# A graph layer with quantile aggregation on one core: index bound in a register, top tile's signs moved before folding, variance on ScalarE, and the last sort's back batches together

## The chip, the cores and the metric

The kernel runs on one core of a Trainium2 chip. The core has five engines, each with a queue of its own that it works off in order: TensorE (PE, matmuls), VectorE (DVE), ScalarE (ACT), GpSimd (POOL) and SyncE (SP, which here only issues DMAs). They wait for each other through semaphores. The metric is the device time of one execution in microseconds (us), the median of several runs.

## The reference

For each of 8 batches of 1024 nodes with 64 channels: layer norm and ReLU give `h`; the adjacency matrix is thinned ("dilated") for nodes with more than 10 neighbours; each node gets a weighted sum of three interpolated quantiles, per channel, over its neighbours; then two small matrix products with a ReLU between, and the input is added back.

```python
h = relu((x - mean) / sqrt(var + 1e-5))              # x: (8, 1024, 64)
adj_ = where(eye, 1.0, adj); nb = (adj_ > 0) & ~eye  # adj: (8, 1024, 1024), 0 or 1
m = nb.sum(-1); rank = cumsum(nb, -1) - 1
skip = where(m > 10, (m + 1) // 2, 1)
removed = nb & ((skip > 1) & mask)[..., None] & ((rank + 1) % skip[..., None] == 0)
adj_d = where(removed | removed.T, 0.0, adj_)
sv = sort(where(adj_d > 0, h[neighbour], big), axis=neighbours)
agg = sum(wt * interpolate(sv, tau * (count - 1))
          for tau, wt in ((.25, .25), (.5, .5), (.75, .25)))
out = x + (relu((h + agg) @ W1 + b1) @ W2 + b2) * mask[..., None]
```

The sort is over the few neighbours that a node has, not over 1024 columns.

## The kernel before, in words

A batch is 8 tiles of 128 nodes (T = 8, P = 128). The work is a list of steps, written out by hand, that every engine walks through in the same order: list 0, 1, 2, 3, sort 0, list 4, 5, sort 1, list 6, 7, sort 2, sort 3. A "list" step finds the neighbours of one batch; a "sort" step takes a group of two batches, (0,1), (2,3), (4,5), (6,7), and also finishes the two batches of the group before. After the steps batches 6 and 7 are finished.

**A list step.** ScalarE turns rows of the adjacency matrix into signs (`sign`, L951; 12 tiles are kept in `signs`), with row sums in `acc`. TensorE "folds" each sign tile: four quarters of 256 columns are weighted by powers of two (`eyes`) and added to a row of keys, so that one 256-wide PSUM row holds four columns in each number (`fold_pair`, two tiles a time, alternating between PSUM banks 0 and 1). VectorE takes the eight largest of each row (`top_entries`, L623 and L624), which frees the bank, and unfolds them into column numbers. Nodes are ordered by degree: TensorE counts (`count_degrees`), VectorE builds the one-hot permutation in fp16 (`make_hot`, L587, eight operations of 128x1024 into the single tile `onehot`). The nodes with the highest degree form the top tile, which needs 16 entries in place of 8. For it `top_hot` (L645) holds the first 128 columns of `onehot`, times each of the four powers of two, and `fold_top` (L1169) permutes and folds in one go with 32 matmuls of 256 columns. TensorE then moves the records to their sorted places (`move_rows` L1194, `move_low` L1207); ScalarE rounds a residue for that (`mid_part` L983), which VectorE needs for `h_low` (L655). VectorE ends the list with a long chain of small operations on the top tile (`list_top` from L665, `list_sorted`) and writes the index list `nidx` (L735). In between VectorE computes the next batch's mean and variance (`statistics`, L573 to L578, into `less_mean` and `var`); ScalarE takes the root (`normalise`, L962), VectorE the reciprocal (`scale_and_shift`, L583), and ScalarE normalises (L966) and issues two DMAs that store the rows.

**Gathers.** GpSimd waits for `nidx` and issues 344 indirect DMAs (`gather`, L533), each of 128 rows of `h`, into the "wires" of the sort. Each has a bound on its indices.

**A sort step.** Ranks of nodes are put in six classes by their number of neighbours (14, 7, 5, 3, 4 and 2 slots, in the order in which they are taken). VectorE runs a sorting network over each class (`sort_class`, L768 minima and L777 maxima), ScalarE multiplies the sorted wires by quantile weights (`weigh`, L1024), TensorE adds them up (`sum_class`, L1229), and after classes 2 and 5 the sums of eight tiles are full and are split into three bf16 parts by ScalarE (`split_sums`, L1040), with TensorE subtracting in between (L1236). In the same step the batches of the group before are finished: before class 0 the first one, before class 1 the second one. `back_order` on VectorE writes the one-hot tile once more, now for the way back; `whole_batch` on TensorE turns the sums back to node order in four quarters (L1250, L1254, L1257) and applies the two matrices (L1269 to L1277); `half_out` on ScalarE copies between them (L1059, L1066, L1075).

Since there is one `onehot` tile, whoever writes it waits for its last user (`hot_user_done`): after a list for the moves, after a finished batch for its fourth turned quarter, as in

```python
                eng.wait_ge(turned, quarter_no(b, FOLD - 1) + 1)
```

A batch can be turned only when all parts of its group are split (`pe.wait_ge(part_out, 3 * chunks_through[g])`).

Of the kernel before, what the change touches and what calls it, by code (L numbers as in the profile page):

```python
# [70 lines left out]
def quantile_gnn(nc, x, adj, nodemask, W1, b1, W2, b2, out):  # L71
# [93 lines left out]
    with ctx:  # L165
# [11 lines left out]
        top_hot = sb("top_hot", [P, FOLD, T, P], FP16)  # L177
# [81 lines left out]
        root = sb("root", [P, 1], FP32)  # L259

# [56 lines left out]
        top_hot_ready = sem("top_hot_ready")  # L317
# [11 lines left out]
        var_ready = sem("var_ready")  # L329
# [77 lines left out]
        def quarters_before_group(g):  # L407
            return FOLD * sum(len(GROUPS[j]) for j in range(g))

# [69 lines left out]
        def _(pool):  # L479
# [47 lines left out]

            def gather(g, k, i):
                r0, nt, slots, _ = CLASSES[k]
                b = GROUPS[g][i]  # L530
                for r in range(nt):
                    for s in range(slots):
# [4 lines left out]
                            bounds_check=N, oob_is_err=False).then_inc(gathered[g, k], 16)  # L537
# [16 lines left out]
        def _(dve):  # L554
# [14 lines left out]
            def statistics(b):  # L569
                dve.wait_ge(x_in, 16 if b == 0 else 32)  # L570
                cut = slice(b * T, (b + 1) * T)
                xb = xh[:, cut, :]
                step(nc.vector.tensor_reduce(less_mean[:, cut], xb, axis=AX.X, op=ALU.add))  # L573
                step(nc.vector.tensor_scalar(less_mean[:, cut], less_mean[:, cut], -1.0 / C, None, ALU.mult))
                step(nc.vector.tensor_tensor(xc[:, :, :], xb, over(less_mean[:, cut], [P, T, C]), ALU.add))
                step(nc.vector.tensor_tensor(xc[:, :, :], xc[:, :, :], xc[:, :, :], ALU.mult))
                step(nc.vector.tensor_reduce(var[:, cut], xc[:, :, :], axis=AX.X, op=ALU.add))
                note(nc.vector.tensor_scalar(var[:, cut], var[:, cut], 1.0 / C, 1e-5, ALU.mult, ALU.add), var_ready)  # L578
# [23 lines left out]
            def list_rows(b):  # L602
# [31 lines left out]
                for t in range(T):  # L634
                    hot = make_hot(use, t, posd[:, t:t + 1])
# [7 lines left out]
                dve.wait_ge(*hot)  # L643
                for q in range(FOLD):
                    note(nc.vector.tensor_scalar(top_hot[:, q, :, :], onehot[:, :, 0:P], float(512 << q), None,  # L645
                                                 ALU.mult), top_hot_ready)
# [254 lines left out]
            note(nc.vector.memset(root[:, :], 1.0), below_made)  # L901
            note(nc.vector.memset(padrow[:, :], BIG), pads_made)
# [9 lines left out]
            for kind, i in STEPS:  # L912
# [13 lines left out]
                for k in range(NK):  # L926
                    if k < len(back):
                        back_order(back[k])
# [16 lines left out]
        def _(act):  # L945
            def sign(t):
                c = t // CH
                act.wait_ge(adj_in[c % NRING], 16 * (c // NRING + 1))
                if t >= NSIGN:
                    act.wait_ge(folded, unit_no((t - NSIGN) // T, PAIRS) + 1)  # L950
# [8 lines left out]
            def normalise(b):  # L959
                cut = slice(b * T, (b + 1) * T)  # L960
                act.wait_ge(var_ready, b + 1)
                act.activation(var[:, cut], var[:, cut], ACT.Sqrt).then_inc(std_ready, 1)  # L962
# [22 lines left out]
            def sorted_records(b):  # L985
                act.wait_ge(rec_moved, b + 1)
                act.activation(srec[:, b, :, :].rearrange("p (a r) w -> p a r w", a=2),  # L987
                               moved_ps[:, :, :, 0:R_H], ACT.Copy).then_inc(srec_in, 1)

# [95 lines left out]
            act.wait_ge(below_made, 2)  # L1085
# [6 lines left out]
            for kind, i in STEPS:  # L1092
                if kind == "list":
                    signs_of(i + 1, 0, 3)
                    mid_part(i)
# [19 lines left out]
                for k in range(NK):  # L1115
                    if k < len(back):
                        half_out(back[k], 0)
                        half_out(back[k], 1)
# [28 lines left out]
        def _(pe):  # L1147
# [13 lines left out]

            def fold_top(b):
                u = unit_no(b, PAIRS)
                pe.wait_ge(fold_free, u - 1)
                pe.wait_ge(top_hot_ready, FOLD * (b + 1))
                nc.tensor.matmul(fold_ps[:, u % 2, 0, :], ones_h[0:2, :], key_rows[:, :], start=True, stop=False)
                for t in range(T):
                    for q in range(FOLD):
                        last = nc.tensor.matmul(fold_ps[:, u % 2, 0, :], top_hot[:, q, t, :],  # L1169
                                                signs[:, (b * T + t) % NSIGN, q * NF:(q + 1) * NF],  # L1170
                                                start=False, stop=(t, q) == (T - 1, FOLD - 1))
# [229 lines left out]
```

## Time and profile before

| | us |
|---|---|
| median of 3 runs (583.83 to 584.32) | 583.84 |
| the profiled execution, its own time | 588.19 |
| its span, from the first instruction to the last | 586.5 |

| engine | busy us | share of the span | instructions |
|---|---|---|---|
| TensorE, matmuls | 427.7 | 73% | 3523 |
| VectorE | 449.2 | 77% | 1803 |
| ScalarE | 278.0 | 47% | 842 |
| GpSimd | 377.1 | 64% | 389 |

"Busy" is the time in which an instruction of the engine runs; an engine that is not busy waits, and a view of the waits says for whom. The granted clock is TensorE's: it is given as a share of 2.4 GHz and stands at that or at 1.2 GHz, 0.787 in the mean of this execution. In the rows below, PE is TensorE, DVE is VectorE, ACT is ScalarE and POOL is GpSimd, "POOLq" is GpSimd's sequencer, and L with a number is a line of the kernel.

### The profile page before, as it was taken

The numbers are of one execution on the slowest core, as the hardware profiler recorded it, in microseconds if no ns is written. First come the engines' busy times: TensorE is split into PE (matmuls) and PEld (weight loads), VectorE is DVE, ScalarE is ACT, GpSimd is POOL, SyncE is SP. The second block draws the span as 40 slices with busy tenths as digits, with TensorE's granted clock in tenths as the row PEclk, the third lists the DMA queues.
The fourth block names the chain that finished last, engine by engine and source line by source line (L and its number), as shares of the span: only waits on it lengthen the run. The fifth ranks groups of instructions, "written<-read, shape, count | busy, mean of one in ns | idle before, by whom it ended". The sixth has DMA issues, their size and how long they took to land.

```text
span 586.5 us, 10949 instructions
## 1 busy us (share of the span) xinstructions
PE 427.7 (73%) x3523; PEld 303.9 (52%) x3523; DVE 449.2 (77%) x1803; ACT 278.0 (47%) x842; POOL 377.1 (64%) x389
## 2 busy tenths in 40 slices
PE   3486969680064877839898767839798699987995
PEld 1273737370052554627675446536576467755674
DVE  3689998999999399999996189799999978842100
ACT  5566373734065725452527635212536826376332
POOL 5005777777777777777777787777777777740000
PEclk9997867686565877768777879687787787976978
DMA  8975975786114466672122361321412151112002
GB/s 276 272 285 147 142 240 170 193 144 208 25 22 25 23 170 203 185 196 55 25 24 22 27 203 27 60 53 33 23 26 25 21 99 24 25 20 53 20 0 40
DMA packets 56962, 56.20 MB, mean 96 GB/s; under 512 B 41284, under 2 KB 43204, under 8 KB 56900
## 3 DMA queue, kind: packets, MB, share of 16 engines
q1 hardware_dynamic: 12612, 35.77, 17.9%
q0 software_dynamic: 11008, 11.29, 17.0%
q10 hardware_dynamic: 33280, 8.39, 6.6%
q8 instruction: 30, 0.49, 0.3%
q14 instruction: 32, 0.26, 0.2%
HBM read 49.13 MB, written 6.29 MB: 95 GB/s over the span
## 4 chain that ended last, share of the span: by engine, by line
DVE 44%; PE 39%; ACT 8%; issue 4%; DMA 3%; SPq 2%; ACTq 0%; DVEq 0%
PE ps L1229 9%; DVE arena L768 8%; DVE arena L777 7%; PE ps L1250 5%; ACT arena L1024 5%; PE ps L1254 5%; DVE onehot L587 5%; PE ps L1169 4%; DMA adj_ring<-in_adj 3%; PE ps L1277 3%; PE ps L1269 3%; PE ps L1270 3%; PE ps L1257 2%; ACT parts L1040 2%; PE ps L1275 2%
## 5 line engine op out<-in xcount | busy, mean ns | idle before, releaser
L533 POOL DMA_INDIRECT arena<-table,nidx x344 | 369.2, 1073 | 144.4 <-issue 104.5
L1229 PE MATMUL ps<-arena,ident 128*128 128x128 f32 (+1 forms) x280 | 80.1, 460 | 59.0 <-ACT arena L1024 58.9
L768 DVE TENSOR_TENSOR arena<-arena 128x128 f32<-128x128 f32 (+1 forms) x416 | 110.4, 310 | 15.3 <-DMA arena<-table,nidx 9.7
L777 DVE TENSOR_TENSOR arena<-arena 128x128 f32<-128x128 f32 (+1 forms) x392 | 103.5, 306 | 1.2
L1229 PEld LDWEIGHTS ps<-arena,ident 128*128 128x128 f32 x280 | 60.6, 282 | 77.5 <-issue 44.5
L1024 ACT ACTIVATE arena<-arena,wgt 128x64 f32<-128x64 f32 x352 | 85.3, 336 | 30.7 <-DVE arena L777 30.7
L951 ACT ACTIVATE signs<-adj_ring,below 128x1024 f16<-128x1024 f32 x64 | 73.1, 1149 | 12.1 <-DMA adj_ring<-in_adj 11.4
L1250 PE MATMUL ps<-onehot,parts 128*128 128x256 f16 x256 | 42.0, 319 | 13.8 <-issue 9.9
L1157 PE MATMUL ps<-signs,eyes 128*128 128x256 f16 x256 | 50.9, 336 | 0.0
L1059 ACT ACTIVATE o_sb<-ps 128x256 f32<-128x256 f32 x32 | 12.3, 383 | 79.7 <-PE ps L1257 79.7
L587 DVE TENSOR_SCALAR onehot<-descend,srec 128x1024 f16<-128x1024 f16 x64 | 26.2, 479 | 29.4 <-PE ps L1257 29.4
L1169 PE MATMUL ps<-signs,top_hot 128*128 128x256 f16 x256 | 45.0, 358 | 0.0
L1254 PE MATMUL ps<-onehot,parts 128*64 128x256 f16 x256 | 40.3, 310 | 0.0
L1250 PEld LDWEIGHTS ps<-onehot,parts 128*128 128x128 bf16 x256 | 27.2, 114 | 23.4 <-issue 17.8
L1169 PEld LDWEIGHTS ps<-signs,top_hot 128*128 128x128 f16 x256 | 32.0, 128 | 12.6 <-issue 1.8
L1254 PEld LDWEIGHTS ps<-onehot,parts 128*64 128x64 bf16 x256 | 29.0, 124 | 10.3 <-issue 8.5
L1207 PE MATMUL ps<-h_low,onehot 128*128 128x64 bf16 x1024 | 31.7, 194 | 2.7 <-ACT srec L987 2.7
L966 ACT ACTIVATE xh<-xh,shift,scale 128x64 f32<-128x64 f32 x64 | 22.1, 427 | 24.0 <-DVE shift L584 24.0
L1207 PEld LDWEIGHTS ps<-h_low,onehot 128*128 128x128 f16 x1024 | 30.7, 99 | 3.7 <-ACT srec L987 3.7
L623 DVE MAX8 ent<-ps 128x8 f32<-128x256 f32 x32 | 13.4, 420 | 23.3 <-PE ps L1157 23.3
L987 ACT ACTIVATE srec<-ps 128x88 f32<-128x88 f32 x8 | 1.9, 243 | 61.3 <-PE ps L1194 61.3
L1157 PEld LDWEIGHTS ps<-signs,eyes 128*128 128x128 f16 x256 | 23.2, 111 | 15.0 <-issue 6.3
(161 smaller groups left out, 621.3 us busy)
## 6 DMA issues: line engine op xcount, KB each, us to landing
adj_ring<-in_adj SPq DMA_DIRECT2D x64, 512.0 KB, 5.2
arena<-table,nidx POOLq DMA_INDIRECT x344, 2.8
table<-xh ACTq DMA_DIRECT2D x8, 256.0 KB, 2.7
h_rows<-xh ACTq DMA_DIRECT2D x8, 256.0 KB, 3.4
xr<-in_x ACTq DMA_DIRECT2D x8, 256.0 KB, 3.8
out<-yb ACTq DMA_DIRECT2D x8, 256.0 KB, 3.9
xh<-in_x SPq DMA_DIRECT2D x1, 256.0 KB, 3.0
table<-padrow SPq DMA_DIRECT2D x8, 0.2 KB
```

What stands on the lines that cost most here:

```text
L533: pool.indirect_dma_start(out=wires(g, k)[:, s, r * len(GROUPS[g]) + i, :], out_offset=None, in_=tables[b][:, :], in_offset=bass.IndirectO ...
L587: return note(nc.vector.tensor_scalar(onehot[:, t, :], descend[:, :], scalar, None, ALU.is_equal), hot_ready)
L768: mins.append(note(nc.vector.tensor_tensor(G[:, mn, :, :], G[:, sa, :, :], G[:, sb_, :, :], ALU.min)))
L777: last = note(nc.vector.tensor_tensor(G[:, mx, :, :], G[:, sa, :, :], G[:, sb_, :, :], ALU.max), sorted_ready if (depth, j) == ends else None)
L951: act.activation(signs[:, t % NSIGN, :], adj_ring[:, c % NRING, t % CH, :], ACT.Sign, bias=below[:, 0:1], accum_out=acc[:, t:t + 1]).then_ ...
L1024: last = act.activation(col, col, ACT.Copy, scale=wgt[:, b % NB, r0 + t, r:r + 1])
L1157: last = nc.tensor.matmul(fold_ps[:, u % 2, s, :], eyes[:, q, :], signs[:, t % NSIGN, q * NF:(q + 1) * NF], start=False, stop=q == FOLD - 1)
L1169: last = nc.tensor.matmul(fold_ps[:, u % 2, 0, :], top_hot[:, q, t, :], signs[:, (b * T + t) % NSIGN, q * NF:(q + 1) * NF], start=False, s ...
L1207: last = nc.tensor.matmul(moved_ps[:, r // 4, r % 4, R_H:RW], onehot[:, t, r * P:(r + 1) * P], h_low[:, s, t, part, :], start=False, stop= ...
L1229: last = nc.tensor.matmul(bank[:, fill:fill + n, :], ident[:, :], G[:, where[r], :, :], start=first and r == 0, stop=False, skip_group_che ...
L1250: nc.tensor.matmul(bank[:, 0:NF], parts[:, where[r], 0:2 * C], onehot[:, r, cols], start=r == 0, stop=r == T - 1)
L1254: nc.tensor.matmul(low, parts[:, where[r], 2 * C:3 * C], onehot[:, r, cols], start=r == 0, stop=False, skip_group_check=True)
```

## The change

Five edits, in one diff.

- The bound of the gathers' indices is put in a register of GpSimd once; before, it was given as a number with every gather.
- The top tile's signs are permuted as they are, by 16 matmuls of 512 columns with `onehot` itself (`move_top`), copied from PSUM to `top_sign` by ScalarE in two halves (`top_signs`, placed ahead of `mid_part`), and then folded like any tile by four matmuls (`fold_top`). `top_hot` and its four VectorE operations are gone. ScalarE's signs of the next batch wait for the move in place of the fold.
- The variance is computed by ScalarE: VectorE keeps the mean, ScalarE squares the eight tiles with the mean as bias and adds up along the row, waits for the squares, and takes the root with 1/C and 1e-5 as scale and bias.
- In the last sort step both back batches are finished before class 0 (`finished_before`); in the other steps one before class 0 and one before class 1 as before.
- A wait for `fold_free` ahead of `tell_all` is dropped, which the order of the new steps makes needless.

The diff, without the declarations of tiles and semaphores:

```diff
+        def finished_before(g, k):
+            back = GROUPS[g - 1] if g >= 1 else []
+            if g == len(GROUPS) - 1:
+                return back if k == 0 else []
+            return back[k:k + 1]
...
+            last_row = pool.alloc_register("last_row")
+            pool.reg_mov(last_row, N)
...
-                            bounds_check=N, oob_is_err=False).then_inc(gathered[g, k], 16)
+                            bounds_check=last_row, oob_is_err=False).then_inc(gathered[g, k], 16)
...
-                step(nc.vector.tensor_scalar(less_mean[:, cut], less_mean[:, cut], -1.0 / C, None, ALU.mult))
-                step(nc.vector.tensor_tensor(xc[:, :, :], xb, over(less_mean[:, cut], [P, T, C]), ALU.add))
-                step(nc.vector.tensor_tensor(xc[:, :, :], xc[:, :, :], xc[:, :, :], ALU.mult))
-                step(nc.vector.tensor_reduce(var[:, cut], xc[:, :, :], axis=AX.X, op=ALU.add))
-                note(nc.vector.tensor_scalar(var[:, cut], var[:, cut], 1.0 / C, 1e-5, ALU.mult, ALU.add), var_ready)
+                note(nc.vector.tensor_scalar(less_mean[:, cut], less_mean[:, cut], -1.0 / C, None, ALU.mult), mean_ready)
...
-                dve.wait_ge(*hot)
-                for q in range(FOLD):
-                    note(nc.vector.tensor_scalar(top_hot[:, q, :, :], onehot[:, :, 0:P], float(512 << q), None,
-                                                 ALU.mult), top_hot_ready)
...
                 for k in range(NK):
-                    if k < len(back):
-                        back_order(back[k])
+                    for b in finished_before(i, k):
+                        back_order(b)
                     sort_class(i, k)
...
                 if t >= NSIGN:
-                    act.wait_ge(folded, unit_no((t - NSIGN) // T, PAIRS) + 1)
+                    act.wait_ge(top_moved, 2 * ((t - NSIGN) // T + 1))
...
-                act.wait_ge(var_ready, b + 1)
-                act.activation(var[:, cut], var[:, cut], ACT.Sqrt).then_inc(std_ready, 1)
+                act.wait_ge(mean_ready, b + 1)
+                for t in range(b * T, (b + 1) * T):
+                    act.activation(xc[:, t % T, :], xh[:, t, :], ACT.Square, bias=less_mean[:, t:t + 1],
+                                   accum_out=var[:, t:t + 1]).then_inc(squared, 1)
+                act.wait_ge(squared, (b + 1) * T)
+                act.activation(var[:, cut], var[:, cut], ACT.Sqrt, bias=small[:, 0:1],
+                               scale=1.0 / C).then_inc(std_ready, 1)
...
+            def top_signs(b):
+                for half in range(2):
+                    act.wait_ge(top_moved, 2 * b + half + 1)
+                    act.activation(top_sign[:, half * 512:(half + 1) * 512], ps[:, half, :],
+                                   ACT.Copy).then_inc(top_in, 1)
...
                     signs_of(i + 1, 0, 3)
+                    top_signs(i)
                     mid_part(i)
...
                 for k in range(NK):
-                    if k < len(back):
-                        half_out(back[k], 0)
-                        half_out(back[k], 1)
+                    for b in finished_before(i, k):
+                        half_out(b, 0)
+                        half_out(b, 1)
                     weigh(i, k)
...
+            def move_top(b):
+                use = use_of["list", b]
+                for half in range(2):
+                    pe.wait_ge(fold_free, unit_no(b, PAIRS - 2 + half) + 1)
+                    for t in range(T):
+                        pe.wait_ge(hot_ready, T * use + t + 1)
+                        last = nc.tensor.matmul(ps[:, half, :], onehot[:, t, 0:P],
+                                                signs[:, (b * T + t) % NSIGN, half * 512:(half + 1) * 512],
+                                                start=t == 0, stop=t == T - 1)
+                    last.then_inc(top_moved, 1)
             def fold_top(b):
-                pe.wait_ge(fold_free, u - 1)
-                pe.wait_ge(top_hot_ready, FOLD * (b + 1))
+                pe.wait_ge(top_in, 2 * (b + 1))
                 nc.tensor.matmul(fold_ps[:, u % 2, 0, :], ones_h[0:2, :], key_rows[:, :], start=True, stop=False)
-                for t in range(T):
-                    for q in range(FOLD):
-                        last = nc.tensor.matmul(fold_ps[:, u % 2, 0, :], top_hot[:, q, t, :],
-                                                signs[:, (b * T + t) % NSIGN, q * NF:(q + 1) * NF],
-                                                start=False, stop=(t, q) == (T - 1, FOLD - 1))
+                for q in range(FOLD):
+                    last = nc.tensor.matmul(fold_ps[:, u % 2, 0, :], eyes[:, q, :], top_sign[:, q * NF:(q + 1) * NF],
+                                            start=False, stop=q == FOLD - 1)
...
                     for pair in range(PAIRS // 2, PAIRS):
                         fold_pair(i, pair)
+                    move_top(i)
                     fold_top(i)
...
                 for k in range(NK):
-                    if k < len(back):
-                        whole_batch(back[k])
+                    for b in finished_before(i, k):
+                        whole_batch(b)
```

## Rows read from the trace of the kernel before

**Rows 1.** The page's part 4: shares of the chain that ended last.

```profile
DVE 44%; PE 39%; ACT 8%; issue 4%; DMA 3%; SPq 2%; ACTq 0%; DVEq 0%
```

**Rows 2.** Line 533: duration ns min/median/max, then first and last start.

```profile
L533 POOLq MOVE  x344: 29/29/29, 47.9 to 504.9; - x172
L533 POOL DMA_INDIRECT arena<-table,nidx x344: 992/1000/2444, 48.7 to 521.4; - x172
```

**Rows 3.** Timeline of GpSimd near its end: start, length, ..., [idle before <-releaser].

```profile
518.76 1.00 POOL L533 DMA_INDIRECT arena<-table,nidx  x1 [0.30 <-issue]
```

**Rows 4.** Timeline of VectorE in the last sort step.

```profile
452.44 3.25 DVE L587 TENSOR_SCALAR onehot<-descend,srec 128x1024 f16<-128x1024 f16 x8
...
479.48 0.49 DVE L777 TENSOR_TENSOR arena<-arena 128x128 f32<-128x128 f32 x2
486.16 3.37 DVE L587 TENSOR_SCALAR onehot<-descend,srec 128x1024 f16<-128x1024 f16 x8 [6.19 <-PE ps L1257]
...
506.77 0.42 DVE L777 TENSOR_TENSOR arena<-arena 128x256 f32<-128x256 f32 x1
...
526.48 0.29 DVE L777 TENSOR_TENSOR arena<-arena 128x128 f32<-128x128 f32 x1
```

**Rows 5.** Waits of VectorE: us in total, times, longest.

```profile
DVE arena L768 <- DMA arena<-table,nidx: 9.7, 3, 6.5
```

**Rows 6.** Timeline of TensorE: batch 4's first and last turn, batch 6's first.

```profile
470.51 1.86 PE L1250 MATMUL ps<-onehot,parts 128*128 128x256 f16 x8 [0.89 <-ACT parts L1040]
...
485.52 0.60 PE L1257 MATMUL ps<-ident,xh 128*64 128x128 f32 x4
...
539.00 1.23 PE L1250 MATMUL ps<-onehot,parts 128*128 128x256 f16 x5 [0.73 <-issue]
```

**Rows 7.** Timeline of ScalarE: weighing in the first and in the last sort.

```profile
179.40 0.83 ACT L1024 ACTIVATE arena<-arena,wgt 128x64 f32<-128x64 f32 x3 [5.37 <-DVE arena L777]
...
188.68 7.25 ACT L1024 ACTIVATE arena<-arena,wgt 128x64 f32<-128x64 f32 x30
...
528.25 7.26 ACT L1024 ACTIVATE arena<-arena,wgt 128x64 f32<-128x64 f32 x30
...
538.30 0.60 ACT L1040 ACTIVATE parts<-ps 128x512 bf16<-128x512 f32 x1 [0.48 <-PE ps L1236]
```

**Rows 8.** Timeline of VectorE in list 1.

```profile
56.77 0.41 DVE L624 MAX8 ent<-ps 128x8 f32<-128x256 f32 x1
...
57.76 1.47 DVE L645 TENSOR_SCALAR top_hot<-onehot 128x1024 f16<-128x1024 f16 x4
...
61.59 0.67 DVE L655 TENSOR_TENSOR h_low<-res,h_low 128x512 bf16<-128x512 f32 x1
...
63.14 0.69 DVE L575 TENSOR_TENSOR xc<-xh,less_mean 128x512 f32<-128x512 f32 x1
...
65.39 0.47 DVE L750 TENSOR_REDUCE wgt<-tent 128x96 f32<-128x288 f32 x1
65.78 0.42 DVE L665 MAX8 top_ent<-ps 128x8 f32<-128x256 f32 x1
```

**Rows 9.** Timeline of TensorE in list 1: the top tile's matmuls.

```profile
59.67 5.72 PE L1169 MATMUL ps<-signs,top_hot 128*128 128x256 f16 x32
```

**Rows 10.** Stretches of the top tile's matmuls; the column after POOL's is the clock.

```profile
88.60:95.20 6.60, 6.60 (x38) 4.80 (x38) 5.81 (x24) 0.63 (x2) 5.05 (x6) 0.54 0.72 255
...
238.40:243.50 5.10, 5.10 (x38) 3.97 (x38) 4.89 (x22) 0.62 (x2) 3.98 (x4) 0.71 0.85 281
```

**Rows 11.** Timeline of ScalarE in list 1 and after it.

```profile
58.47 0.61 ACT L983 ACTIVATE h_low<-res 128x512 bf16<-128x512 f32 x1
...
78.43 2.76 ACT L966 ACTIVATE xh<-xh,shift,scale 128x64 f32<-128x64 f32 x8 [3.22 <-DVE shift L584]
```

**Rows 12.** Timeline of VectorE before list 0.

```profile
19.90 0.20 DVE L583 RECIPROCAL scale<-var 128x8 f32<-128x8 f32 x1 [10.80 <-ACT var L962]
```

**Rows 13.** Groups by line: busy us, mean ns of one, idle before.

```profile
L951 ACT ACTIVATION_READ_ACCUMULATOR signs<-adj_ring,below 128x1 f32 x64 | 12.8, 199 | 0.0
```

More of the change, by code:

```diff
@@ L176, in quantile_gnn @@
         arena = sb("arena", [P, ARENA], FP32)
-        top_hot = sb("top_hot", [P, FOLD, T, P], FP16)
+        top_sign = sb("top_sign", [P, N], FP16)
         recm = sb("recm", [P, 2, T, RW], FP16)
@@ L259, in quantile_gnn @@
         root = sb("root", [P, 1], FP32)
+        small = sb("small", [P, 1], FP32)
         ps = ctx.enter_context(nc.psum_tensor("ps", [P, 8, 512], FP32))
@@ L316, in quantile_gnn @@
         hot_ready = sem("hot_ready")
-        top_hot_ready = sem("top_hot_ready")
+        top_moved = sem("top_moved")
+        top_in = sem("top_in")
         rec_ready = sem("rec_ready")
@@ L328, in quantile_gnn @@
         weights_ready = sem("weights_ready")
-        var_ready = sem("var_ready")
+        mean_ready = sem("mean_ready")
+        squared = sem("squared")
         std_ready = sem("std_ready")
@@ L634, in list_rows @@
                 for t in range(T):
-                    hot = make_hot(use, t, posd[:, t:t + 1])
+                    make_hot(use, t, posd[:, t:t + 1])
                 dve.wait_ge(high_ready, b + 1)
@@ L901, in _ @@
             note(nc.vector.memset(root[:, :], 1.0), below_made)
+            note(nc.vector.memset(small[:, :], 1e-5), below_made)
             note(nc.vector.memset(padrow[:, :], BIG), pads_made)
@@ L1083, in store @@
                 act.dma_start(out_t[:, b * T:(b + 1) * T, :], yb[:, n % NY, :, :]).then_inc(out_done[n % NY], 16)
-            act.wait_ge(below_made, 2)
+            act.wait_ge(below_made, 3)
             act.activation(root[:, :], root[:, :], ACT.Sqrt)
@@ L1214, in tell_all @@
                 pe.wait_ge(spread_ready, b + 1)
-                pe.wait_ge(fold_free, unit_no(b, PAIRS + 1) - 1)
                 nc.tensor.matmul(all_ps, ones_f[:, :], spread[:, :, :], start=True, stop=True).then_inc(folded, 1)
```

## Prediction

> **What bounds the kernel now.** I read the chain of work that ended last first, then each engine's timeline backwards from the end, and the waits last. The chain is shared by VectorE (44%) and TensorE (39%) [rows 1], so no one engine sets the time; which wait ends last has to be read stage by stage. Two kinds of stage alternate. In a "list" step one batch goes down a chain from VectorE to TensorE and back; in a "sort" step VectorE sorts six classes, ScalarE weighs what is sorted and TensorE sums it and finishes the group before.
>
> GpSimd looks like a bound: 344 gathers run from 48.7 to 521.4 us, nearly without a stop [rows 2]. But VectorE waits for gathered data three times only, 9.7 us in all [rows 5], all in the last sort, and ScalarE is then still further behind. VectorE ends the last class at 526.48 + 0.29 = 526.77 us [rows 4]; ScalarE is weighing until 528.25 + 7.26 = 535.51 [rows 7]; TensorE begins the last two batches at 539.00 [rows 6] and the span ends at 586.5.
>
> The sum is made against this profiled execution (span 586.5 us, its own time 588.19), which is 4.35 us above the median of the three runs, 583.84; I add the same microseconds to the median.
>
> **Part 1, the bound in one register.** It can take away at most 344 moves of 29 ns on GpSimd's sequencer. The gathers are 0.30 us apart. Is that the move? The last move is at 504.9 us, the gathers go on to 521.4 [rows 2], and those that follow no move any more stand the same 0.30 us apart [rows 3]. So the moves run ahead of the engine and the gap belongs to the gather. I take 0. If I am wrong, the whole gap goes: 344 x 0.30 = 103 us of GpSimd's time. That would free only the 9.7 us of rows 5, and part 2 frees those anyway, so both ends give the same time.
>
> **Part 2, both back batches first in the last sort.** The diff moves three things in the last sort step: batch 5's `back_order` on VectorE ahead of class 0's sort, its `whole_batch` on TensorE ahead of class 0's sum, its two `half_out` on ScalarE ahead of class 0's weighing. No DMA issue passes another queue's work. `back_order(5)` overwrites the one `onehot` tile, so it waits until TensorE has turned all of batch 4. That wait is met at 485.52 + 0.60 = 486.12 us: turning batch 4 starts at 470.51, when the sums of group 2 are out [rows 6]. Before, VectorE sorted class 0 in the meantime (455.69 to 479.97) and idled 6.19 us [rows 4]. After, all six sorts are queued behind the wait, with ScalarE's weighing and TensorE's sums behind them. VectorE idles from 452.44 + 3.25 = 455.69 to 486.16, 30.5 us, where it now idles 6.2 + 9.7 = 15.9.
>
> From there, in durations of before: one-hots to 489.5, class 0 takes 479.97 - 455.69 = 24.3 us, to 513.8; classes 1 and 2 take 507.19 - 489.5 = 17.7 us, to 531.5 [rows 4]. The last gather has started 10 us before that [rows 2]. What follows is ScalarE weighing class 2, splitting the sums, and weighing the rest. The first sort shows that run undisturbed: first weighing of class 2 at 179.40, last weighing ended at 188.68 + 7.25 = 195.93, so 16.5 us [rows 7]. Put together from the last sort's rows it is a little less: twenty weighings at 7.25/30 = 0.24 us are 4.8, a split takes from 535.50 to 538.30 + 0.60 = 538.90, 3.4, and the remaining thirty 7.25, together 15.5 [rows 7]. Last weighing ended: 531.5 + 15.5 to 16.5 = 547.0 to 548.0, against 535.50. The end moves by 11.5 to 12.5; I take **+12.1**, nearer to the row that has the whole run. The rest (three copies, the last two batches) is the same work in the same order; `back_order(6)` is done some 5 us after VectorE's last sort at 541.4, so before TensorE wants it at 551.
>
> **Part 3, variance by ScalarE.** Three VectorE operations of 0.69 us and a small one leave each list step: from 63.14 to 65.39 in list 1, 2.25 us [rows 8]. ScalarE gets eight squares with a sum. A weighing of the same 128x64 takes 0.24 us each; reading an accumulator takes 0.199 us [rows 7, 13]. So one square costs between 0.24 and 0.44; I take 0.35, nearer to the upper end since the read is there but partly overlaps, 2.8 us for eight and 0.1 for the wait before the root: 2.9 (1.9 to 3.6). In lists 1 to 7 ScalarE has cover: it idles 3.22 us before it may normalise, 0.4 of that VectorE's two small operations [rows 11]. The squares just fill the 2.8 that are left. Without that cover a list costs up to 0.8 us more. In batch 0 there is no cover: VectorE already waits 10.80 us for the root, released by ScalarE after its last sign [rows 12]. The squares stand behind those signs, so everything, GpSimd's first gather too, starts **+2.9** later.
>
> The row of batch 0 shows ScalarE as the one waited for, and work is put on it. The Trainium skill, "ScalarE: Activation LUTs", section "Rules for kernel authors", says to do additions and multiplications on VectorE and not on ScalarE; going by it alone, the squares would be a loss in every list, while the 3.22 us of cover let me charge one batch of eight.
>
> **Part 4, the top tile.** Before, in list 1: the third pair of maxima frees its bank at 56.77 + 0.41 = 57.18, the four `top_hot` operations take 1.47 us until 59.23, the 32 matmuls run from 59.67 to 65.39, `list_top` starts at 65.78 [rows 8, 9]. After: `top_hot` is gone, and the raw signs start to move 0.15 us after the bank is free, 57.33. They are 16 matmuls of 512 columns, as many columns as before. That time X is the unknown. The old 32 ran at a granted clock of 0.54 of full (list 2) to 0.71 (list 5) in their stretch [rows 10], part of it at 1.2 and part at 2.4 GHz; 16 x 512 columns are 3.4 us at the upper and 6.8 at the lower level, so 4.8 to 6.3 us at those shares. Today TensorE stands idle for `top_hot` before them and would not then, so the clock should rise no later; I take X = 4.9, near the row with the higher share.
>
> Then a new wait: ScalarE stands in `top_signs` with `mid_part`, the stores and five signs queued behind, and VectorE waits for `mid_part`. Drain and hop take 0.3 (an estimate from the 0.39 us between 65.39 and 65.78), the copy of the second half 0.60 (the 512-wide split copy [rows 7]), `mid_part` 0.6 less a small overlap, 0.53 [rows 11], then VectorE from `h_low` to `list_top` 65.78 - 61.59 less the 2.25 removed, 1.94. `list_top` starts at 57.33 + X + 3.37 = 60.70 + X, 65.6 for X = 4.9, against 65.78. The fold itself (key row and four matmuls) ends earlier than that and TensorE's moves behind it stay in step. So the 1.47 us of `top_hot` and the 2.25 of statistics come to 0.2 in list 1: what is late next is `mid_part`. Lists 0, 4 and 6 have no `weights` at this place, which is 65.78 - 65.39 = 0.4 us of those 1.94, so they gain 0.6. Over the eight lists: 8 x -0.2 + 3 x -0.4 = **-2.8** (X = 4.1: -9; X = 6.0: +6).
>
> **Sum:** 0 + 12.1 + 2.9 - 2.8 = +12.2: 583.84 + 12.2 = **596.0 us** (span 598.7).
>
> **Rivals.**
> *The clock comes up early.* The new matmuls follow the pairs without a gap, and if TensorE runs at 2.4 GHz from their first column, X = 3.5 in each list and the lists give 2.8 + 8 x 1.4 = 14.0: 583.84 + 12.1 + 2.9 - 14.0 = 584.8. For it: no idle stretch ahead. Against it: even with all 32 in one row the stretch never got above 0.71. The Trainium skill, "TensorE: Matmul & The Clock Gate", Part 1, has the low clock as the default that activity releases; by that rule this rival would gain, and the rise inside the matmuls in the rows agrees with it. Chance 0.10.
> *ScalarE becomes the bound of the lists.* The squares cost 0.44 each and the signs behind `top_signs` come late. Then the lists gain nothing and lose the uncovered 0.5 us in seven: 583.84 + 12.1 + 3.6 + 3.5 = 603. For it: the cover is used up to the last tenth. Against it: the second sign pair after `top_signs` waits for TensorE's moves today as well. Chance 0.14.
> *The other side: batch 4's turns come early.* Each microsecond by which they end before 486.12 comes off; from 12.1 us on the reorder gains, since ScalarE's weighing then follows VectorE directly. With 20 us it is 576. It needs the sums of group 2 out by 450 in place of 470, and nothing in the change touches them. Chance 0.04.
> *The register speeds the gathers up after all.* Chance 0.1, same time, within the forecast.
>
> **How the numbers follow.** Forecast 0.72, rivals 0.10, 0.14, 0.04. Its own terms make 596.0 - 7 to + 9.5 (X and the price of a square); the range 589 to 605 takes in the second rival and leaves out the first and third. About 0.2% (1.2 us) is what a measurement here tells from no change: faster 0.04, same 0.05 (half of the first rival), slower 0.91.
>
> **What would show it.** In the profile after: a wait of about 30 us of VectorE's one-hots for TensorE's turns near 456 us, and no wait for gathers; 0.30 us between gathers as before; VectorE's wait for the root in batch 0 at 13 to 14 us; `h_low` on VectorE waiting for `mid_part` in each list; the signs' matmuls 4 to 6 us long. It is wrong if VectorE finds something to do in those 30 us, or if the lists change by more than a microsecond each.

## The result and the profile after

The changed kernel takes **594.8 us** (median of four, 593.98 to 597.33), 584.1 before on the same chip (584.08; 583.84 was the median of the runs shown ahead). The ratio is **1.0157, 95% interval 1.0118 to 1.0196**: slower by 9.2 us (6.9 to 11.5) by the ratio, by 10.7 by the medians. The ratios, here and below, leave out executions more than 1.5% above the fastest of the same kernel (such as one of 593.69 us of the kernel before), while the medians hold them. The forecast was +12.2 us, 596.0.

The profiled execution of after took 594.16 us, near its median, with a span of 592.4. That of before lay 4.35 us above its median, so the two spans differ by 5.9 only. Differences within the traces are therefore taken between neighbouring events.

The page of after, parts 1 and 4 (busy time, share of the span, instructions; then the shares of the chain, which answer to [rows 1]):

```profile
PE 430.5 (73%) x3427; PEld 290.8 (49%) x3427; DVE 421.6 (71%) x1740; ACT 309.9 (52%) x986; POOL 369.9 (62%) x389
DVE 49%; PE 37%; ACT 7%; issue 5%; DMA 1%; SPq 1%; ACTq 0%; DVEq 0%
```

VectorE has lost 27.6 us of work and ScalarE has gained 31.9. VectorE's share of the chain has grown from 44 to 49% all the same: its one-hots and the sorts of classes 0 to 2, from 480.15 to 525.4 us, now stand on the chain one behind the other, where TensorE and ScalarE stood before. VectorE's timeline of the last sort step answers to [rows 4]:

```profile
447.11 3.25 DVE L596 TENSOR_SCALAR onehot<-descend,srec 128x1024 f16<-128x1024 f16 x8
480.15 3.26 DVE L596 TENSOR_SCALAR onehot<-descend,srec 128x1024 f16<-128x1024 f16 x8 [29.79 <-PE ps L1283]
483.33 0.69 DVE L773 TENSOR_TENSOR arena<-arena 128x128 f32<-128x128 f32 x3
...
534.63 0.29 DVE L782 TENSOR_TENSOR arena<-arena 128x128 f32<-128x128 f32 x1
```

From 450.36 to 480.15 us VectorE does nothing: 29.8 us in one wait, where before it sorted class 0 and then waited 6.19. Then it sorts without a gap. In its waits (us in total, times, longest) the gathers of [rows 5] no longer appear:

```profile
DVE onehot L596 <- PE ps L1283: 50.7, 2, 29.8
DVE h_low L660 <- ACT h_low L994: 23.6, 8, 4.3
...
DVE scale L592 <- ACT var L972: 12.5, 1, 12.5
```

TensorE's timeline, for [rows 6], has the turn that is waited for, and batch 6's first:

```profile
479.52 0.60 PE L1283 MATMUL ps<-ident,xh 128*64 128x128 f32 x4
...
544.67 1.86 PE L1276 MATMUL ps<-onehot,parts 128*128 128x256 f16 x8 [0.73 <-issue]
```

And ScalarE's timeline, for [rows 7], what follows the sorting:

```profile
525.41 4.88 ACT L1041 ACTIVATE arena<-arena,wgt 128x64 f32<-128x64 f32 x20 [5.38 <-DVE arena L782]
531.27 0.60 ACT L1057 ACTIVATE parts<-ps 128x512 bf16<-128x512 f32 x1 [0.97 <-PE ps L1255]
...
533.92 7.26 ACT L1041 ACTIVATE arena<-arena,wgt 128x64 f32<-128x64 f32 x30
```

Batch 4 is turned at 480.12 (6.0 us sooner than before, from the lists), yet the last weighing ends at 541.18 (5.7 us later). From the one to the other it is 61.1 us, 49.4 before: **+11.7**. From there to the end of the span it is 51.2 and 51.0.

Batch 0, ScalarE before (the end of the last sign):

```profile
19.58 0.19 ACT L951 ACTIVATION_READ_ACCUMULATOR signs<-adj_ring,below 128x1 f32 x1
```

And after (the last sign, the first of eight squares, each followed by a row that reads the accumulator, and the root), then VectorE, for [rows 12]:

```profile
18.46 0.19 ACT L957 ACTIVATION_READ_ACCUMULATOR signs<-adj_ring,below 128x1 f32 x1
18.55 0.33 ACT L969 ACTIVATE xc<-xh,less_mean 128x64 f32<-128x64 f32 x1
18.79 0.19 ACT L969 ACTIVATION_READ_ACCUMULATOR xc<-xh,less_mean 128x1 f32 x1
18.89 0.33 ACT L969 ACTIVATE xc<-xh,less_mean 128x64 f32<-128x64 f32 x1
...
21.34 0.30 ACT L972 ACTIVATE var<-var,small 128x8 f32<-128x8 f32 x1
```
```profile
21.67 0.20 DVE L592 RECIPROCAL scale<-var 128x8 f32<-128x8 f32 x1 [12.51 <-ACT var L972]
```

The last sign ends at 18.65, `scale` starts 3.02 us later. Before, the sign ended at 19.77 and `scale` started 0.13 later: **+2.89** by this step, of which an earlier arrival of the last adjacency rows in this execution hides 1.1.

List 1, VectorE for [rows 8], then the top tile's matmuls on TensorE for [rows 9] and ScalarE for [rows 11]:

```profile
57.20 0.41 DVE L633 MAX8 ent<-ps 128x8 f32<-128x256 f32 x1
...
63.42 0.69 DVE L660 TENSOR_TENSOR h_low<-res,h_low 128x512 bf16<-128x512 f32 x1 [2.73 <-ACT h_low L994]
64.03 0.68 DVE L586 TENSOR_REDUCE less_mean<-xh 128x8 f32<-128x512 f32 x1
...
65.21 0.42 DVE L670 MAX8 top_ent<-ps 128x8 f32<-128x256 f32 x1
```
```profile
57.67 4.56 PE L1187 MATMUL ps<-signs,onehot 128*128 128x512 f16 x16 [0.23 <-DVE ent L633]
```
```profile
62.27 0.60 ACT L1004 ACTIVATE top_sign<-ps 128x512 f16<-128x512 f32 x1 [1.13 <-PE ps L1187]
62.76 0.62 ACT L994 ACTIVATE h_low<-res 128x512 bf16<-128x512 f32 x1
```

VectorE stands 2.73 us in front of `h_low`: the copies, `mid_part` and then `h_low` run one behind the other, as foreseen. Measured from the end of the eight one-hots to `list_top`'s first maximum, the eight lists took 78.2 us in all before (10.1, 9.9, 10.3, 9.7, 9.7, 9.7, 9.9, 9.0) and take 71.0 now (8.7, 8.9, 8.4, 10.0, 7.5, 8.9, 10.1, 8.5). Up to the index list, some 11 us further on, it is 167.2 us before and 160.9 now, so the lists gain some **6.3 us**. How much reaches the end is less sure: from batch 0's `scale` to the turn of batch 4 the traces have 466.22 us before and 458.45 now, 7.8 less. The granted clock in the new matmuls, for [rows 10] (stretch, length, then busy time and count of PE, PEld, DVE, ACT and POOL, then the clock):

```profile
85.90:90.00 4.10, 4.07 (x16) 1.61 (x16) 2.92 (x20) 2.84 (x5) 3.19 (x4) 0.88 0.72 200
113.40:119.10 5.70, 5.69 (x16) 1.93 (x16) 2.90 (x20) 2.24 (x5) 4.18 (x6) 0.63 0.84 271
204.80:208.40 3.60, 3.58 (x16) 1.44 (x16) 2.87 (x20) 0.60 (x1) 2.69 (x4) 1.00 0.89 305
337.80:343.90 6.10, 6.10 (x16) 2.11 (x16) 2.92 (x20) 0.60 (x1) 4.58 (x6) 0.58 0.49 136
```

They take 3.6 to 6.1 us, 4.8 in the mean. In list 4 (the third row) the clock stands at 2.4 GHz from their first column on; in the other lists they start at the lower level, 0.43 us apart, and go on 0.22 us apart, and the granted clock of their stretch is 0.58 to 0.88. (For list 0 the view gives 1.00, but the distances there are 0.43 us at first, too.)

### The profile page after: what moved, and what is told of

Read it like the earlier page. It is cut to its first block, busy times and chain, and to the rows that moved or that the text cites. A ratio compares the mean times of both kernels' runs of the same rounds, so it can differ in the third digit from the quotient of the medians.

```text
span 592.4 us, 10503 instructions
## 1 busy us (share of the span) xinstructions
PE 430.5 (73%) x3427; PEld 290.8 (49%) x3427; DVE 421.6 (71%) x1740; ACT 309.9 (52%) x986; POOL 369.9 (62%) x389
## 3 DMA queue, kind: packets, MB, share of 16 engines
q0 software_dynamic: 11008, 11.29, 16.5%
## 4 chain that ended last, share of the span: by engine, by line
DVE 49%; PE 37%; ACT 7%; issue 5%; DMA 1%; SPq 1%; ACTq 0%; DVEq 0%
DVE arena L773 12%; DVE arena L782 10%; PE ps L1255 9%; PE ps L1187 7%; DVE onehot L596 6%; PE ps L1276 4%; PE ps L1280 4%; ACT arena L1041 3%; PE ps L1295 2%; PE ps L1296 2%; PE ps L1303 2%; ACT parts L1057 2%; PE ps L1283 2%; DMA adj_ring<-in_adj 1%; PE ps L1301 1%
## 5 line engine op out<-in xcount | busy, mean ns | idle before, releaser
L546 POOL DMA_INDIRECT arena<-table,nidx x344 | 363.0, 1055 | 145.2 <-issue 104.5
L1255 PE MATMUL ps<-arena,ident 128*128 128x128 f32 (+1 forms) x280 | 82.1, 476 | 69.4 <-ACT arena L1041 69.4
L1255 PEld LDWEIGHTS ps<-arena,ident 128*128 128x128 f32 x280 | 63.1, 294 | 87.2 <-issue 48.9
L1175 PE MATMUL ps<-signs,eyes 128*128 128x256 f16 x256 | 55.1, 358 | 0.0
L1187 PE MATMUL ps<-signs,onehot 128*128 128x512 f16 x128 | 38.5, 468 | 4.1 <-DVE ent L633 4.1
L1276 PEld LDWEIGHTS ps<-onehot,parts 128*128 128x128 bf16 x256 | 27.4, 115 | 23.2 <-issue 17.8
L1280 PEld LDWEIGHTS ps<-onehot,parts 128*64 128x64 bf16 x256 | 28.7, 123 | 10.1 <-issue 8.4
L1175 PEld LDWEIGHTS ps<-signs,eyes 128*128 128x128 f16 x256 | 24.3, 116 | 17.0 <-issue 8.5
L1173 PE MATMUL ps<-key_rows,ones_h 2*128 2x256 f16 x64 | 21.9, 342 | 8.7 <-ACT signs L957 8.7
L1187 PEld LDWEIGHTS ps<-signs,onehot 128*128 128x128 f16 x128 | 14.1, 116 | 28.2 <-issue 12.7
L977 ACT ACTIVATE xh<-xh,shift,scale 128x64 f32<-128x64 f32 x64 | 22.1, 427 | 10.9 <-DVE shift L593 10.9
```

What stands on the lines that cost most here:

```text
L546: pool.indirect_dma_start(out=wires(g, k)[:, s, r * len(GROUPS[g]) + i, :], out_offset=None, in_=tables[b][:, :], in_offset=bass.IndirectO ...
L1175: last = nc.tensor.matmul(fold_ps[:, u % 2, s, :], eyes[:, q, :], signs[:, t % NSIGN, q * NF:(q + 1) * NF], start=False, stop=q == FOLD - 1)
L1187: last = nc.tensor.matmul(ps[:, half, :], onehot[:, t, 0:P], signs[:, (b * T + t) % NSIGN, half * 512:(half + 1) * 512], start=t == 0, sto ...
L1255: last = nc.tensor.matmul(bank[:, fill:fill + n, :], ident[:, :], G[:, where[r], :, :], start=first and r == 0, stop=False, skip_group_che ...
L1276: nc.tensor.matmul(bank[:, 0:NF], parts[:, where[r], 0:2 * C], onehot[:, r, cols], start=r == 0, stop=r == T - 1)
L1280: nc.tensor.matmul(low, parts[:, where[r], 2 * C:3 * C], onehot[:, r, cols], start=r == 0, stop=False, skip_group_check=True)
```

## The experiments

Each is compared with the kernel before on the same chip; there that took 587.5 us (experiments 1 to 3), 587.2 (4, 5 and the first kernel of 6) and 586.2 (the last kernel), so the ratios count rather than the times.

**1. The reorder undone, and the reorder alone.** In the first, the two lines that the change puts ahead of the last `return` of `finished_before` leave the changed kernel:

```diff
             back = GROUPS[g - 1] if g >= 1 else []
-            if g == len(GROUPS) - 1:
-                return back if k == 0 else []
             return back[k:k + 1]
```

> The changed kernel with the one edit on the last sort step undone: batch 5 is finished ahead of class 1 again, not ahead of class 0. Theory (VectorE's stall behind the second back order is the loss): 594.8 - 11.7 = 583.1 us, within 2; the 29.8 us wait of VectorE for the turns shrinks to a few us and waits for gathers come back, some 10 to 15 us. Rival 1 (the loss is in the lists: squares on ScalarE and the wait in top_signs; the last sort is bound by gathers anyway): it stays at 593 to 596.

Measured: 584.1 us, ratio 0.9953 (0.9925 to 0.998). VectorE's waits:

```profile
DVE onehot L594 <- PE ps L1281: 29.1, 2, 23.7
DVE h_low L658 <- ACT h_low L992: 24.9, 8, 3.8
...
DVE arena L771 <- DMA arena<-table,nidx: 10.9, 3, 6.6
```

Of the 29.1 us, 23.7 are the wait of batch 7's one-hots, behind the last sort, which the kernel before has as well (23.2); the one in front of class 1 is down to 5.5.

The second puts the same function, and its three uses on VectorE, ScalarE and TensorE, into the kernel before:

```diff
-                    if k < len(back):
-                        back_order(back[k])
+                    for b in finished_before(i, k):
+                        back_order(b)
```

> The kernel before with only the edit on the last sort step. Theory: 584 + 12 = 596 us (594 to 598), with one wait of VectorE for the turns of 30 us and last weighing about 12 us later than 535.5. Rival 1: 584, no change. The prediction's other terms are not in this kernel, so this is the +12.1 alone.

Measured: 598.4 us, ratio 1.0179 (1.0115 to 1.0244), or 10.5 us. The wait is there alone, too, and the last weighing ends at 545.71, 10.2 us later than before, although batch 4 is turned 2.4 us sooner (VectorE's wait, then ScalarE's timeline):

```profile
DVE onehot L593 <- PE ps L1263: 53.7, 2, 30.2
```
```profile
538.45 7.26 ACT L1030 ACTIVATE arena<-arena,wgt 128x64 f32<-128x64 f32 x30
```

So the reorder by itself makes the loss, and the other three parts together make a small gain: 1.0179 and 0.9953 multiply to 1.0131, within the interval of the whole change.

**2. Whose order it is.** Only VectorE goes back to the old order; ScalarE and TensorE keep the new one.

```diff
-                    for b in finished_before(i, k):
+                    for b in back[k:k + 1]:
                         back_order(b)
```

> The changed kernel, with VectorE's order in the last sort step as before (class 0 is sorted ahead of batch 5's one-hots) while TensorE and ScalarE still finish batch 5 ahead of class 0. Theory (it is VectorE's idle time that counts): 580 to 584 us. Rival 2 (it is that ScalarE weighs class 0, and TensorE sums it, only after batch 5): 593 to 596, as the changed kernel.

Measured: 580.7 us, ratio 0.9915 (0.9872 to 0.9959). The move of the other two engines costs nothing, so VectorE's wait in front of the sort is the whole loss: this one line is worth 2.4% against the changed kernel. In the profile VectorE's wait for batch 4's turns is 5.23 us, and ScalarE, which has both back batches behind it, weighs almost in one go:

```profile
480.05 3.43 DVE L596 TENSOR_SCALAR onehot<-descend,srec 128x1024 f16<-128x1024 f16 x8 [5.23 <-PE ps L1283]
```
```profile
503.42 13.93 ACT L1041 ACTIVATE arena<-arena,wgt 128x64 f32<-128x64 f32 x58
...
521.07 7.25 ACT L1041 ACTIVATE arena<-arena,wgt 128x64 f32<-128x64 f32 x30
```

VectorE ends its sort at 523.57 here, ScalarE its weighing at 528.32: 4.8 us behind VectorE, where before it was 8.7 [rows 4, 7]. Whether that makes it better than the old order throughout is not settled; the intervals of 0.9915 and 0.9953 overlap.

**3. `mid_part` ahead of the copies.** The forecast put `mid_part` as what is late next in the lists. Here ScalarE takes it first:

```diff
+                    mid_part(i)
                     top_signs(i)
-                    mid_part(i)
```

> The changed kernel with mid_part ahead of top_signs on ScalarE, so that VectorE's h_low does not stand behind the copies. Theory (mid_part is what is late next in the lists): VectorE's wait of 23.6 us in all for mid_part goes, the top tile's fold is next, about 1 us later than VectorE; 1.0 us less in seven lists, 588 us (586 to 590). Rival (TensorE's moves behind the fold set the list's end anyway): 594 to 595.

Measured: 589.1 us, ratio 1.0013 (0.9978 to 1.0048), against 1.0157 with the copies first. The eight lists take 60.6 us by the measure used above, 10.4 less. The wait for `mid_part` is gone; in its place the fold is waited for, and the 29.7 us in the last sort stay:

```profile
DVE onehot L596 <- PE ps L1283: 50.5, 2, 29.7
...
DVE top_ent L670 <- PE ps L1197: 13.2, 8, 2.5
```

By this measure the order of two steps on ScalarE is worth more than part 4 itself (7.2). Not all of it reaches the end: from the first list's one-hots to the last list's it is 331.8 us, 337.5 with the copies first, 344.2 before, so 5.7 for the order and 6.7 for part 4 with the variance's move.

**4. One part at a time.** First the top tile alone in the kernel before (variance on VectorE, old order, bound as a number): `top_hot` out, `move_top` and `top_signs` in. The dropped wait for `fold_free` belongs to this run; it was not run by itself.

```diff
-                for q in range(FOLD):
-                    note(nc.vector.tensor_scalar(top_hot[:, q, :, :], onehot[:, :, 0:P], float(512 << q), None,
-                                                 ALU.mult), top_hot_ready)
...
+                    top_signs(i)
```

> The kernel before with only the top tile's edit (signs moved, copied, folded; statistics stay on VectorE; old order in the last sort; number as bound). Theory (the copies put mid_part, h_low and then the statistics one behind the other ahead of list_top): the 2.25 us of variance no longer lie beside the fold, so list_top comes 8.9 + 2.25 = 11.1 us after the one-hots in place of 9.8 in seven lists: 587.5 + 9 = 596 us (592 to 599). Rival (the statistics stay hidden behind the fold): 584 to 588.

Measured: 598.5 us, ratio 1.0163 (1.0101 to 1.0226). Its profiled execution took 603.95 us, 5.5 above the median, so only the order of its events is used. VectorE in list 1:

```profile
65.79 0.69 DVE L660 TENSOR_TENSOR h_low<-res,h_low 128x512 bf16<-128x512 f32 x1 [3.30 <-ACT h_low L989]
66.40 0.68 DVE L582 TENSOR_REDUCE less_mean<-xh 128x8 f32<-128x512 f32 x1
...
68.85 0.69 DVE L586 TENSOR_REDUCE var<-xc 128x8 f32<-128x512 f32 x1
...
70.04 0.42 DVE L670 MAX8 top_ent<-ps 128x8 f32<-128x256 f32 x1
```

Before, the statistics filled the time in which VectorE waited for the fold. Now they stand behind `h_low`, which stands behind `mid_part`, and the fold has been done since 66.1 us.

Then the variance alone:

```diff
-                step(nc.vector.tensor_tensor(xc[:, :, :], xb, over(less_mean[:, cut], [P, T, C]), ALU.add))
-                step(nc.vector.tensor_tensor(xc[:, :, :], xc[:, :, :], xc[:, :, :], ALU.mult))
-                step(nc.vector.tensor_reduce(var[:, cut], xc[:, :, :], axis=AX.X, op=ALU.add))
...
+                    act.activation(xc[:, t % T, :], xh[:, t, :], ACT.Square, bias=less_mean[:, t:t + 1],
+                                   accum_out=var[:, t:t + 1]).then_inc(squared, 1)
```

> The kernel before with only the variance on ScalarE. Theory (batch 0 pays 2.9 us, the lists are covered and get back at most what VectorE was later than the fold, 2.8 us over seven lists): 587.5, within 2. Rival (the squares are uncovered in every list): 590 to 595. Second rival (2.25 us fewer on VectorE come back in full in seven lists): 575.

Measured: 591.7 us, ratio 1.008 (1.0056 to 1.0104), or 4.7 us (3.3 to 6.1): outside what I expected, and at the time of the first rival. But its mechanism isn't in the trace. Two waits, of VectorE and of ScalarE:

```profile
DVE top_ent L663 <- PE ps L1173: 19.5, 8, 3.2
```
```profile
ACT xh L970 <- DVE shift L582: 3.8, 8, 0.5
```

ScalarE's 24.0 us of waiting for `shift` fall to 3.8, so the squares do fill that cover. The 7 x 2.25 us that leave VectorE in the lists (batch 0's are ahead of them) come back as its wait for the fold, 19.5 us where it was 3.8, and the eight lists take 76.9 us, 1.3 less than before. VectorE's row for [rows 12]:

```profile
23.60 0.20 DVE L581 RECIPROCAL scale<-var 128x8 f32<-128x8 f32 x1 [14.51 <-ACT var L965]
```

In this profile the first list starts 3.7 us later than before (2.9 by the squares, 0.8 by a later last sign) and the last index list is ready 3.5 us later: the loss is batch 0's, and the lists give nothing. What lifts the measured 4.7 above 2.9, if it is not the scatter of the kernel before (584.2 to 589.8), stays open.

The two parts alone make 1.0163 and 1.008; with the register they are 0.9953 (the first experiment). They need each other: as the waits above show, the top tile's edit takes the fold out of VectorE's way, and only the variance's move shortens what VectorE then has left to do behind `mid_part`.

**5. The register alone.**

```diff
+            last_row = pool.alloc_register("last_row")
+            pool.reg_mov(last_row, N)
...
-                            bounds_check=N, oob_is_err=False).then_inc(gathered[g, k], 16)
+                            bounds_check=last_row, oob_is_err=False).then_inc(gathered[g, k], 16)
```

> The kernel before with only the bound in one register. Theory: 587.5 us, no change beyond the spread of either kernel; 0.30 us between gathers as before, although the 344 moves of the sequencer are gone. Rival (the move is part of the gap): gaps under 0.28 us, and up to 9.7 us less, the gather waits of the last sort.

Measured: 588.4 us, ratio 0.9999 (0.9962 to 1.0035). The row of 344 moves is gone, the gathers are no shorter than they were [rows 2], and neither is the gap between them (GpSimd's idle time, us and times):

```profile
L536 POOL DMA_INDIRECT arena<-table,nidx x344: 996/1024/2454, 49.2 to 525.5; - x172
...
  issue: 104.5, 343
```

**6. Towards a better kernel.** To the kernel of experiment 2, batch 0's variance goes back to VectorE, which waits there anyway:

```diff
+                if b == 0:
...
+                    step(nc.vector.tensor_tensor(xc[:, :, :], xc[:, :, :], xc[:, :, :], ALU.mult))
+                    note(nc.vector.tensor_reduce(var[:, cut], xc[:, :, :], axis=AX.X, op=ALU.add), mean_ready)
```

> The changed kernel with VectorE's old order in the last sort (as in the run before of that kind, 580.7 us) and with batch 0's variance back on VectorE, the other seven on ScalarE. Theory (+2.9 in batch 0 is a term of its own, and it moves the first gather too, which the last sort waits for): 580.7 - 2.9 = 577.8 us; VectorE's wait for the first root falls from 13 to under 11 us and the first index list comes 2.9 us sooner. Rival (VectorE waits for the last sign anyway): 580.7.

Measured: 577.6 us, ratio 0.9869 (0.9805 to 0.9933). The interval overlaps that of experiment 2, so the 3.1 us between them are as forecast but not settled by the times; VectorE's wait for the first root is 10.0 us here and 13.6 there. Then `mid_part` ahead of the copies as well (the diff of experiment 3):

> The changed kernel with VectorE's old order of the back batches, batch 0's variance on VectorE, and mid_part ahead of the top tile's copies on ScalarE. With mid_part later, and all else the same, the median was 577.57 us, and in its profile VectorE's last sort waits 11.0 us for the gathers in 3 waits, which come 344 in a row from GpSimd with no wait but the one for the first list (first gather at 47.1, last at 515.1 us, 60.8 us ahead of the end of the span). Moving mid_part alone was worth 5.7 us in the changed kernel, where VectorE's waits for the gathers had gone down to 3.0 us. Theory: the gathers now bound, so of the some 0.9 us that each of eight lists gains only the first list's counts: some 576.5 us (575 to 578), the gathers' waits 13 us or more in VectorE's last sort, the last gather some 60 us ahead of the end. Rival: the lists still bound, so that the gain adds up over the eight: 571 to 573 us, and the gathers' waits stay at 11 us or less. Second rival: the copies behind mid_part hold the top tile's fold in every list (2.5 us at most in the changed kernel) and VectorE's statistics, so that nothing or less is gained: 578 to 580 us.

Measured: **575.7 us, ratio 0.9803 (0.9758 to 0.9847)**, faster than both kernels. VectorE's waits, first of the kernel without and then of the one with the earlier `mid_part`:

```profile
DVE h_low L667 <- ACT h_low L1002: 26.6, 8, 3.9
...
DVE arena L780 <- DMA arena<-table,nidx: 11.0, 3, 6.2
```
```profile
DVE arena L780 <- DMA arena<-table,nidx: 18.0, 5, 7.6
DVE top_ent L677 <- PE ps L1205: 14.7, 8, 2.5
```

The lists take 63.8 us in place of 73.9, and 7.0 of these 10.1 us come back as waits for gathers. The profiled executions differ by 0.9 us (577.74 and 576.80): little of the lists' gain is left, as the theory has it. With the 30 us wait gone, GpSimd's row of gathers is what bounds the last sort.

## Why the prediction was right

**Part 1.** Right: nothing, and the gap is the gather's own (experiment 5).

**Part 2.** Right in place, mechanism and size: +12.1 said, +11.7 in the trace, +10.5 (6.8 to 14.3) by the reorder alone. Its steps held one by one. The idle time was put at 30.5 us and was 29.8; its two ends came 5.3 and 6.0 us sooner. The three classes were put at 24.3 + 17.7 = 42.0; from the end of the one-hots at 483.41 to the first weighing of class 2 at 525.41 it is 42.0. The weighing behind was put at 15.5 to 16.5 and took 541.18 - 525.41 = 15.8. What was argued then and is shown now is that VectorE's part of the move is the loss (experiment 2).

**Part 3.** Right: 2.9 said and 2.89 measured in batch 0. A square costs 0.333 us, the distance of two starts; 0.35 was taken. VectorE's wait for the first root is 12.5 us and not 13 to 14, since the last sign came 1.1 us sooner. In lists 1 to 7 the cover held, and was larger than said: ScalarE's wait for `shift` still has 10.9 us left of 24.0, so the rival in which ScalarE bounds the lists had less ground than its 0.14. With the variance alone, too, batch 0 loses and the lists do not (experiment 4); so the Trainium skill's rule against multiplications on ScalarE ("ScalarE: Activation LUTs", "Rules for kernel authors") is borne out here in one batch of eight. That the squares would do no good without the top tile's move (experiment 4) was in none of the steps.

**Part 4.** The mechanism was right, `mid_part` late next with VectorE waiting in front of `h_low` in all eight lists, but the term was **mis-sized: -2.8 said, some -6.3 measured**. It was not the unknown X: 4.8 us in the mean, 4.9 was taken. It was what I added around it. From the freed bank to `list_top` I had 0.15 + X + 3.37; list 1 has 65.21 - 57.61 - 4.56 = 3.04 in place of 3.52. The matmuls start 0.06 us behind the bank, the copy starts 0.04 behind them where I gave 0.3 for drain and hop, and VectorE needs 1.79 from `h_low` to `list_top`, not 1.94. Lists 2, 3 and 5 have the same 2.97 us between the matmuls' end and `list_top` as list 1, and lists 0, 4 and 6 have 2.58 where the forecast makes 2.97. About half a microsecond in each of eight lists is most of the 4.4 us by which the one-hots' measure (-7.2) misses the forecast; the shorter X is the rest. An interval read at one place (65.39 to 65.78, with a busy engine on the far side) was taken for a hop. By the forecast's own sign, lists that change by more than a microsecond each, it held only in the mean (0.9 us): the eight changed by +0.3 to -2.1, four of them by a microsecond or more.

The size of -6.3 is not sure to better than 2 us. From batch 0 to batch 4's turn it is 7.8 (above); by the times, experiment 1 has -2.8 us (-4.4 to -1.2) for parts 1, 3 and 4 together, which beside part 3's +2.9 leaves -5.7 (-7.3 to -4.1) for part 4, in a kernel whose last sort waits a little longer for the gathers (10.9 us, 9.7 before). Each is clear of -2.8.

**Sum.** The terms as measured are 11.7 + 2.9 - 6.3 = 8.3, close to the 9.2 of the ratio and within its interval; of the 3.9 by which the forecast's 12.2 lies above them, 3.5 are part 4's. That 596.0 stands only 1.2 us from the median of 594.8 is in part luck: by the ratio the miss is 3.0 us. The first rival, the clock at 2.4 GHz from the first column on (X = 3.5 in each list), came about in one list of eight: 3.6 us in list 4, 4.1 to 6.1 in the others.

## What to carry to other kernels

Before an instruction that waits is moved forward in an in-order queue, read the length of its wait at the new place and add up what then stands behind it; the same steps may be moved freely on the engines that do not wait there. Two edits that hand work from one engine to another can each be a loss, or bring nothing, and be a gain together, where each removes only one of two waits that end at about the same time; so test them together before either is dropped. And when a copy is added to an engine, put it behind, not in front of, what the busiest engine is waiting for.

## What was not expected of the hardware

The gathers' whole row got shorter where `top_hot` is gone: from the first to the last start 466.5 us in after and 467.6 to 469.4 in the six other kernels without it, against 471.9 to 476.3 in the four with it (before, the reorder alone, the variance alone, the register alone). In before, one gather that ran beside the four `top_hot` operations (86.75 to 88.16 us on VectorE) took 1.65 us, its neighbour 1.00:

```profile
86.67 1.65 POOL L533 DMA_INDIRECT arena<-table,nidx  x1 [0.30 <-issue]
88.63 1.00 POOL L533 DMA_INDIRECT arena<-table,nidx  x1 [0.30 <-issue]
```

Five gathers of before stretch beside `top_hot` like this, some 3.3 us; none can in after. Gathers beside the one-hots stretch in both kernels, the longest to 2.44 us (at 455.32) in before and 2.45 us (at 483.05) in after. The Trainium skill, "GPSIMD Engine Reference", "Key points", says that GpSimd and VectorE share their ways into the on-chip memory and contend there under some VectorE operations, which fits; that it is the cause was not tried apart, and the rest of the 6 us is not traced. A square that accumulates costs ScalarE 0.333 us in a row of them: the row that reads the accumulator (0.19) lies beside the squares on either side of it. The normalising operations of the same 128x64, which accumulate nothing, stand 0.33 us apart as well (eight in 2.76 us, [rows 11]), so here the sum came free, and their row would have priced the square better than the weighing's 0.24.
